# A stage between two graph layers: where the scores come from, which engine scales the last block, and where the branch stands

## The diff under test

The scores are reduced from y times v, with v centred beforehand (its mean over the features subtracted), and then multiplied by the inverse deviation, in place of being reduced from the normalised x. GpSimd's product with v thus waits for the residual sum, and no longer for the normalised chunk. VectorE does the four products of the last block. The range check moves from chunk 5 to 6, and its last reduction ahead of chunk 7. The largest score is found ahead of the branch, between parts of the last normalisations. ScalarE squares as soon as two of a chunk's four tiles are projected, and a root on a spare column stands ahead of the stage. The branches on TensorE and VectorE stand behind the largest score.

```diff
-CHECK = 5
+SCALE = 5
+CHECK = 6
...
         def _(pool):
...
             pool.wait_ge(agg_mm[1], AGG0 + STEPS)
+            pool.wait_ge(v_ready, 1)
             for c in range(NC):
-                if c == INVERT:
-                    pool.wait_ge(z_inv_in, NB * H * 16)
-                    for b in range(NH):
-                        for g in range(NG):
-                            cols = agg[:, g, (NB - 1) * IB + b * HALF:(NB - 1) * IB + (b + 1) * HALF]
-                            nc.gpsimd.tensor_tensor(cols, cols, z_wide[:, g, b * HALF:(b + 1) * HALF], ALU.mult).then_inc(agg_n_ready, 1)
-                pool.wait_ge(res_normed[0], c * TC + TC)
-                x1_c = fifth[:, c * (TC * XW):(c + 1) * (TC * XW)].rearrange("p (t c) -> p t c", c=XW)[:, :, 0:F]
-                nc.gpsimd.tensor_tensor(sq_all[:, c * CH:(c + 1) * CH].rearrange("p (t f) -> p t f", f=F), x1_c,
+                pool.wait_ge(res_ready[0], c + 1)
+                nc.gpsimd.tensor_tensor(sq_all[:, c * CH:(c + 1) * CH].rearrange("p (t f) -> p t f", f=F),
+                                        y_all[:, c * CH:(c + 1) * CH].rearrange("p (t f) -> p t f", f=F),
                                         rows_sb[:, 3, :].unsqueeze(1).to_broadcast([P, TC, F]), ALU.mult).then_inc(prod_ready[0], 1)
...
         def _(pe):
...
-                last.then_inc(y_mm[m], 1)
+                    last.then_inc(y_mm[m], 1)
...
+            def largest_score(m):
+
+                pe.wait_ge(score_max_ready, m + 1)
+                nc.tensor.matmul(ps[0:1, 4, 0:P], score_top[:, 0:1], ident_sb[:, :], start=True, stop=True).then_inc(score_rows_mm, 1)
+                pe.wait_ge(score_top_ready, m + 1)
+                nc.tensor.matmul(ps[:, 5, 0:1], ones[0:1, :], score_top[0:1, 1:2], start=True, stop=True).then_inc(score_top_mm, 1)
...
+            largest_score(0)
             pe.wait_ge(any_bad_ready[0], 1)
...
-            pe.wait_ge(score_max_ready, 1)
-            nc.tensor.matmul(ps[0:1, 4, 0:P], score_top[:, 0:1], ident_sb[:, :], start=True, stop=True).then_inc(score_rows_mm, 1)
-            pe.wait_ge(score_top_ready, 1)
-            nc.tensor.matmul(ps[:, 5, 0:1], ones[0:1, :], score_top[0:1, 1:2], start=True, stop=True).then_inc(score_top_mm, 1)
...
             pe.wait_ge(x1_ready, 1)
+            pe.wait_ge(res_normed[0], NC * TC)
...
         def _(act):
...
             leave(NB - 1, 0)
+            nc.scalar.activation(spare[:, :], eps_col[:, :], ACT.Sqrt)
...
-                act.wait_ge(y_mm[m], c + 1)
                 for t in range(TC):
+                    act.wait_ge(y_mm[m], c * TC + t // 2 * 2 + 2)
...
         # VectorE, residual(m, c)
-                if c >= 2:
-                    scores(m, c - 2)
                 dve.wait_ge(y_normed[m], (c + 1) * TC)
...
                 nc.vector.tensor_reduce(y_sum[:, c * TC:(c + 1) * TC], tiles(chunk(y_all, c)), AX.X, ALU.add).then_inc(res_sum[m], 1)
+                if 1 <= c < NC - 1:
+                    scores(m, c - 1)
                 dve.wait_ge(res_sum[m], c + 1)
...
+            def scaled_scores(m, c):
+
                 dve.wait_ge(res_dev[m], c + 1)
                 nc.vector.reciprocal(ln_stat(1, 2, c), ln_stat(1, 2, c)).then_inc(res_scale[m], 1)
                 dve.wait_ge(res_scale[m], c + 1)
+                dve.wait_ge(score_tick[m], c + 1)
+                col = stat[:, 4, c * TC:(c + 1) * TC]
+                nc.vector.tensor_tensor(col, col, ln_stat(1, 2, c), ALU.mult).then_inc(score_scaled[m], 1)
+
+            def res_normalise(m, c, tiles_of=range(TC)):
+
+                for t in tiles_of:
                     nc.vector.tensor_scalar(x1_tile(c, t), y_tile(c, t), ln_stat(1, 0, c, t), ln_stat(1, 2, c, t), ALU.add, ALU.mult).then_inc(res_normed[m], 1)
...
+            def over_last_z():
+
+                dve.wait_ge(z_inv_in, NB * H * 16)
+                for b in range(NH):
+                    for g in range(NG):
+                        cols = agg[:, g, (NB - 1) * IB + b * HALF:(NB - 1) * IB + (b + 1) * HALF]
+                        nc.vector.tensor_tensor(cols, cols, z_wide[:, g, b * HALF:(b + 1) * HALF], ALU.mult).then_inc(agg_n_ready, 1)
 
             def middle(m):
 
                 for c in range(NC):
                     if m == 0 and c == INVERT:
                         invert(NB - 1)
+                    if m == 0 and c == SCALE:
+                        over_last_z()
                     if m == 0 and c == CHECK:
                         check(0, z_sb[:, :], z_tmp)
-                    residual(m, c)
-                    if c >= 1:
-                        res_normalise(m, c - 1)
                     if m == 0 and c == NC - 1:
                         any_bad_of(0)
+                    residual(m, c)
+                    if 1 <= c < NC - 1:
+                        scaled_scores(m, c - 1)
+                        res_normalise(m, c - 1)
                 scores(m, NC - 2)
+                scaled_scores(m, NC - 2)
+                scores(m, NC - 1)
+                scaled_scores(m, NC - 1)
+                dve.wait_ge(score_scaled[m], NC)
+                nc.vector.tensor_reduce(score_top[:, 0:1], stat[:, 4, :], AX.X, ALU.max).then_inc(score_max_ready, 1)
+                res_normalise(m, NC - 2, (0, 1))
+                dve.wait_ge(score_rows_mm, m + 1)
+                nc.vector.tensor_reduce(score_top[0:1, 1:2], ps[0:1, 4, 0:P], AX.X, ALU.max).then_inc(score_top_ready, 1)
+                res_normalise(m, NC - 2, (2, 3))
+                dve.wait_ge(score_top_mm, m + 1)
+                nc.vector.tensor_scalar(stat[:, 5, 0:1], ps[:, 5, 0:1], 0.0, -1.0, ALU.max, ALU.mult).then_inc(x1_ready, 1)
                 res_normalise(m, NC - 1)
-                scores(m, NC - 1)
-                dve.wait_ge(score_tick[m], NC)
-
+
+            def centred_v():
+
+                link(nc.vector.tensor_reduce(q_range[:, 2:3], rows_sb[:, 3, :], AX.X, ALU.add))
+                link(nc.vector.tensor_scalar(q_range[:, 2:3], q_range[:, 2:3], -1.0 / F, None, ALU.mult))
+                nc.vector.tensor_scalar(rows_sb[:, 3, :], rows_sb[:, 3, :], q_range[:, 2:3], None, ALU.add).then_inc(v_ready, 1)
+
+            centred_v()
             dve.wait_ge(agg_mm[0], AGG0 + STEPS)
...
             middle(0)
             dve.wait_ge(any_bad_ready[0], 1)
             with nc.vector.If(any_bad(nc.vector, 0) > 0):
...
-            nc.vector.tensor_reduce(score_top[:, 0:1], stat[:, 4, :], AX.X, ALU.max).then_inc(score_max_ready, 1)
-            dve.wait_ge(score_rows_mm, 1)
-            nc.vector.tensor_reduce(score_top[0:1, 1:2], ps[0:1, 4, 0:P], AX.X, ALU.max).then_inc(score_top_ready, 1)
-            dve.wait_ge(score_top_mm, 1)
-            nc.vector.tensor_scalar(stat[:, 5, 0:1], ps[:, 5, 0:1], 0.0, -1.0, ALU.max, ALU.mult).then_inc(x1_ready, 1)
```

More of the change, by code:

```diff
@@ L235, in gnn_kernel @@
         prod_ready = [sem(f"prod_ready_{m}") for m in range(2)]
+        score_scaled = [sem(f"score_scaled_{m}") for m in range(2)]
         score_tick = [sem(f"score_tick_{m}") for m in range(2)]
+        v_ready = sem("v_ready")
         score_rows_mm = sem("score_rows_mm")
@@ L383, in _ @@
             z_inv_wide(NB - 1)
-            sp.wait_ge(y_mm[0], NC)
+            sp.wait_ge(y_mm[0], NC * TC)
             sp.wait_ge(any_bad_ready[0], 1)
@@ L389, in _ @@
                 sp.dma_start(adj_in[:, 0, :].rearrange("p (t f) -> p t f", f=F), x[0:IB, :].rearrange("(t p) f -> p t f", p=P)).then_inc(x_again, 16)
-                sp.wait_ge(y_mm[1], NC)
+                sp.wait_ge(y_mm[1], NC * TC)
             with sp.Fori(0, STEPS // RING) as kk:
@@ L635, in _ @@
                     projected(1, c)
-            pe.wait_ge(score_max_ready, 1)
-            nc.tensor.matmul(ps[0:1, 4, 0:P], score_top[:, 0:1], ident_sb[:, :], start=True, stop=True).then_inc(score_rows_mm, 1)
-            pe.wait_ge(score_top_ready, 1)
-            nc.tensor.matmul(ps[:, 5, 0:1], ones[0:1, :], score_top[0:1, 1:2], start=True, stop=True).then_inc(score_top_mm, 1)
+                largest_score(1)
+                pe.wait_ge(x1_ready, 2)
             pe.wait_ge(x1_ready, 1)
+            pe.wait_ge(res_normed[0], NC * TC)
             with pe.Fori(0, NB // 2) as pair:
@@ L817, in _ @@
                 middle(1)
+                act.wait_ge(x1_ready, 2)
             def squares(n, c):
@@ L1162, in residual, with scores @@
                 nc.vector.tensor_reduce(y_sum[:, c * TC:(c + 1) * TC], tiles(chunk(y_all, c)), AX.X, ALU.add).then_inc(res_sum[m], 1)
+                if 1 <= c < NC - 1:
+                    scores(m, c - 1)
                 dve.wait_ge(res_sum[m], c + 1)
                 nc.vector.tensor_scalar(ln_stat(1, 0, c), y_sum[:, c * TC:(c + 1) * TC], -1.0 / F, None, ALU.mult).then_inc(res_mean[m], 1)
-            def res_normalise(m, c):
+            def scores(m, c):
+                if m == 1:
```

(12 more changed lines are left out.)

## The computation

```python
def _L0_gnn_ref(x, adj, W, attn_src, attn_dst, edge_W, edge_b, fuse_W, fuse_b, ln_g, ln_b):
    h = (x @ W.T).reshape(n, H, D)                       # 8 heads of 16
    attn = a_src[:, None, :] + a_dst[None, :, :] + adj[:, :, None] * edge_W[:, 0] + edge_b
    attn = softmax(leaky_relu(where(adj > 0, attn, -inf)), axis=1)
    h_out = einsum('ijh,jhd->ihd', attn, h).reshape(n, H * D)
    y = layernorm(h_out @ fuse_W.T + fuse_b) * ln_g + ln_b
    return relu(y)

def _L1_gnn_ref(inputs, adj, H_v):
    scores = squeeze(inputs @ H_v, -1)
    logits = where(adj != 0, adj * scores[None, :], lowest)
    weights = softmax over the edges of a row
    return weights @ inputs

x = _layernorm(x + _L0_gnn_ref(x, adj, ...))
x = _layernorm(x + _L1_gnn_ref(x, adj, H_v))
```

## The kernel as it stood

| what | us |
|---|---|
| median of 3 runs | 1689.91 (1687.1 to 1691.11) |
| profiled execution, own time | 1688.52 |
| its span | 1686.7 |
| VectorE busy | 1548.7 (92%) |
| ScalarE busy | 1490.4 (88%) |
| TensorE busy | 1421.6 (84%) |
| GpSimd busy | 915.0 (54%) |

### One profiled run, no edit

One profiled execution on the slowest core, in us unless ns is written; L12 is line 12 of the kernel. 1 busy time (PEld: TensorE's weight loads), 2 busy tenths in 40 slices (PEclk: granted clock), 3 DMA queues, 4 the chain that ended last, 5 costly groups with the idle time before them and its releaser, 6 DMA issues.

```text
span 1686.7 us, 37942 instructions
## 1 busy us (share of the span) xinstructions
PE 1421.6 (84%) x13278; PEld 606.3 (36%) x13278; DVE 1548.7 (92%) x1570; ACT 1490.4 (88%) x1542; POOL 915.0 (54%) x673
## 2 busy tenths in 40 slices
PE   5888888888888888888888888888888885799997
PEld 3222222222222222222222222222222234799997
DVE  4999999999999999999999999999999988777865
ACT  2999999999999999999999999999999985768874
POOL 3666666666666667666666676666666743000000
PEclk8799999999999999999999999999999998899998
DMA  5011111111111211111112111111121101988774
GB/s 169 28 52 51 53 52 52 53 52 53 57 50 52 76 50 50 51 52 51 50 51 75 50 50 51 51 51 50 51 75 50 50 27 28 364 273 316 274 274 145
DMA packets 50135, 147.83 MB, mean 88 GB/s; under 512 B 6600, under 2 KB 15304, under 8 KB 50024
## 3 DMA queue, kind: packets, MB, share of 16 engines
q1 hardware_dynamic: 50008, 146.84, 26.2%
q10 hardware_dynamic: 64, 0.13, 0.1%
HBM read 144.26 MB, written 2.69 MB: 87 GB/s over the span
## 4 chain that ended last, share of the span: by engine, by line
DVE 38%; PE 37%; issue 21%; DVEq 2%; ACT 0%; POOL 0%; DMA 0%; SPq 0%; POOLq 0%; ACTq 0%
DVE big L970 35%; PE ps L650 14%; PE ps L528 11%; PE ps L535 5%; PE ps L549 5%; DVEq L968 2%; PE ps L595 1%; DVE fifth L1172 1%; DVEq L970 0%; PE ps L500 0%; POOL big L484 0%; DVE stat L1181 0%; PE ps L508 0%; DMA big<-xT 0%; DVE y_sum L1162 0%
## 5 line engine op out<-in xcount | busy, mean ns | idle before, releaser
L970 DVE SCALAR_TENSOR_TENSOR big<-ps,low_d,fifth 128x1024 f32<-128x1024 f32 x1024 | 1232.4, 1276 | 33.0 <-PE ps L535 31.0
L706 ACT ACTIVATE big<-big,w_exp 128x1024 f32<-128x1024 f32 x1024 | 1152.0, 1144 | 80.3 <-DVE big L970 55.2
L549 PE MATMUL ps<-big,h_tile 128*32 128x256 f32 x8192 | 629.3, 391 | 0.0
L535 PE MATMUL ps<-q_rows,pick_sb 24*128 24x512 bf16 x2048 | 400.1, 387 | 169.0 <-DVE big L970 169.0
L423 POOL TENSOR_TENSOR fifth<-fifth,adj_in 128x1024 f32<-128x1024 f32 x130 | 331.2, 2568 | 377.5 <-DVE fifth L884 377.5
L535 PEld LDWEIGHTS ps<-q_rows,pick_sb 24*128 24x128 bf16 x2048 | 96.3, 91 | 644.4 <-DVE big L970 560.6
L549 PEld LDWEIGHTS ps<-big,h_tile 128*32 128x32 f32 x8192 | 175.5, 108 | 226.7 <-issue 190.6
L430 POOL TENSOR_TENSOR rest<-rest 128x1024 bf16<-128x1024 f32 x130 | 246.7, 1898 | 10.2
L428 POOL TENSOR_TENSOR rest<-adj_in 128x1024 f32<-128x1024 f32 x130 | 246.2, 1894 | 0.0
L650 PE MATMUL ps<-fifth,big 128*128 (+1 forms) x2048 | 231.4, 277 | 2.8 <-DVE big L1221 2.8
L650 PEld LDWEIGHTS ps<-fifth,big 128*128 128x128 f32 x2048 | 231.2, 194 | 2.9 <-DVE big L1221 2.9
(11 more groups left out here) (131 smaller groups left out, 291.7 us busy)
## 6 DMA issues: line engine op xcount, KB each, us to landing
adj_in<-adjT SPq DMA_DIRECT2D x128, 512.0 KB, 3.9
agg<-adjT SPq DMA_DIRECT2D x128, 512.0 KB, 5.3
z_wide<-z_inv_rows SPq DMA_DIRECT2D x32, 128.0 KB, 4.8
big<-xT SPq DMA_DIRECT2D x4, 512.0 KB, 5.6
adj_in<-x SPq DMA_DIRECT2D x4, 512.0 KB, 4.2
out<-big SPq DMA_DIRECT2D x8, 256.0 KB, 5.9
big<-pick SPq DMA_DIRECT2D x1, 512.0 KB, 7.0
q_rows<-part_dram SPq DMA_DIRECT2D x2, 192.0 KB
```

The costliest lines, as they stand in the source:

```text
L535: last = nc.tensor.matmul(z_ps[:, q, b, :], pick_sb[b * HP:b * HP + QT, h, :], q_rows[b * HP:b * HP + QT, ib * IB + b * HALF:ib * IB + (b ...
L549: last = nc.tensor.matmul(acc[c * HP:(c + 1) * HP, g, b, half * QUART:(half + 1) * QUART], h_tile[:, q, g * HG + c, :], weights[:, q, g * ...
L706: nc.scalar.activation(weights[:, q, h, :], weights[:, q, h, :], ACT.Exp, scale=w_exp[:, h:h + 1]).then_inc(weight_ready, 1)
L970: nc.vector.scalar_tensor_tensor(out=weights[:, q, h, :], in0=z_ps[:, q, :, :].rearrange("p b n -> p (b n)"), scalar=low_d[:, bass.ds((jt ...
```

## Measured

Run time stayed within half a per cent, down by 0.21%.

The changed kernel takes 1685.82 us (median of 11 runs, 1684.63 to 1687.23) against 1688.82 for the kernel before: ratio 0.9979, interval 0.9970 to 0.9987, so 3.5 us or 0.2% faster (2.2 to 5.1 us by the interval; the medians themselves differ by 3.0). The profiled execution took 1687.23 us, its span is 1685.4.

What follows compares the result with a forecast made beforehand. VectorE was taken to set the end where the change acts. Start and middle 0.75 us, plus the tail's 4.3 less 0.6 of waiting for GpSimd, gave 4.4 us saved and 1685.5 us, between 1682.5 and 1688.8.

Steps and rivals of the forecast that it cites:

- the start and the middle of the stage: Between the layers, ahead of the tail: an earlier third chunk and a nearly even exchange of work, together 0.75 us saved.
- its tail: From the last mean to the second layer's first mask: 8.0 us in place of 12.3, so 4.3 saved.
- waiting for GpSimd: At the last mean on VectorE: it may wait 0.6 us because GpSimd's product now runs beside it.
- the branch, now behind it, 1.28: VectorE's branch behind the last normalisation: 1.28 us, taken from the gap after the last score reduction before.
- the middle, called even: Normalisation 4.02 to 1.12 saves 2.9; products cost 2.7, small products 0.2 per chunk, check 0.3; shorter GpSimd waits return 0.7.
- The start: Third chunk: squaring by pairs of tiles brings it about 0.5 us earlier; one score reduction (0.69) falls into VectorE's idle time.
- The way to be slower: GpSimd's product holds up VectorE by 1.27 us eight times: 10 us lost against 4.4 gained, 1695.5; chance of slower 0.06.

## Looking back

### Why the prediction was right in its sum and wrong in two terms

The forecast was 1685.5 us from 1689.91, 4.4 us faster; the kernel became 3.5 us faster, to 1685.8, inside the range. The forecast was made of 0.75 us in the start and the middle of the stage and 3.7 in its tail (4.3 less 0.6 of waiting for GpSimd); measured were 3.0 and 0.6. So the tail fell short by 3.1 us and the start and middle gave 2.2 more than forecast, and that these two errors nearly cancel is luck. The forecast time lies even nearer, 0.3 us off, because the median that it started from was 1.1 us above the later one.

**The main cause of the gain is the order of the scores.** With the scores reduced from y, GpSimd's product and the last two normalisations no longer stand between the last mean and the maximum. The order alone, put back in a kernel whose branch jumps over less code, made the time go from 1681.0 to 1685.9 us and the stage 4.7 us longer. The forecast's tail, 8.0 us in place of 12.3, was right in its mechanism but for one term: the squares and root of the last chunk took 2.0 us, reciprocal and product 0.4, the maximum's exchange 2.0, the mask 1.25, as summed.

**The step that failed: "the branch, now behind it, 1.28".** The forecast took the gap that the kernel before showed after its last score reduction and moved it behind the last normalisation. The normalisation and the branch together took 5.95 us (1434.69 to 1440.64), not 2.40: VectorE got its first instruction behind the branch 5.36 us after the jump. That gave 3.55 of the 4.3 us of the tail back. It is a matter of where code lies. With part of the path that is never taken left out, so that the jump spans 97 instructions and not 237, the kernel took 1681.0 us; with 44 instructions that never run added to the kernel before (262 and not 218), it took 1694.2 in place of 1688.6. And the tile loads of the second layer, already running at the jump, seem to make the wait longer: in a single run with them held back it was 2.76 us. So the measured 3.5 us are a gain of 8.2 in the stage (64.05 to 55.83 with the short jump) less a loss of 4.6 (55.83 to 60.47).

That VectorE waits for code is inferred from these runs. The traces list transfers of instructions, none around the short gap of the kernel before but at least one in each long wait, and in four traces (waits of 5.36, 6.47, 2.76 and 5.28 us) the wait ends 1.8 to 1.9 us after the last of them began. They do not list the engine that a transfer is for. The waits agree with the Trainium skill, "Runtime: NRT & Kernel Launch", section "Instruction fetch mechanics": a taken branch whose target is not among the blocks of instructions held by the engine has to fetch it before going on. No run here shows where the blocks begin, so why the target behind 218 instructions was at hand and the one behind 237 was not stays open.

**The second step that was off: the middle, called even, saved 2.5 us.** The forecast put the 2.7 us of the four products, moved to VectorE, against the 2.9 that a normalisation slowed beside GpSimd would get back, and both were about right: the products took 2.4 (1413.21 to 1415.61), the normalisation fell from 4.02 to 1.03. It overlooked that the range check also ran beside GpSimd: in the kernel before its first two operations took 1.37 us each on 128x256, twice the 0.68 of an operation on 128x512. Alone they take 0.28 and 0.43, and the check as a whole went from 3.53 to 1.70 (to the next reciprocal at 1421.98), 1.8 saved. With the products back on GpSimd and the check back beside them, the stage behind the third chunk was 1.5 us longer; the two were not put back one by one. The trace agrees with the Trainium skill, "SBUF — State Buffer", section "Who interferes with whom", which says that VectorE's two-port or two-input operations and GpSimd's share one pair of ports, and that the later one waits for the whole of the other. The remaining 1.0 us or so of the middle was not isolated. Nor does VectorE alone set the end any more at this place: the chain goes through the projection of chunk 6 (6.42 us on TensorE from 1414.55) and ScalarE's root to the reciprocal at 1421.98, and VectorE's check was done only 0.1 us before that.

**The branch's place is a small term.** With the short jump, the branch ahead of the maximum made the stage 0.57 us longer; the times overlap. Behind the maximum it is almost hidden by the first exponential, but only where no wait follows the jump.

**The start** gave the 0.5 us that was forecast: with squaring by pairs of tiles the squares behind the third chunk's projection take 0.64 us of the chain and not 1.15.

**The way to be slower did not happen.** The forecast's fear was that GpSimd's product, started with each residual sum, holds up VectorE by its whole 1.27 us in all eight chunks. It runs beside VectorE's reductions, which keep their 0.69 us. From the third chunk on only the last mean was held: it took 0.63 us of the chain for 0.17, where 0.6 of waiting had been allowed, and ended at 1430.26, as GpSimd's product did (1428.97 to 1430.24).

### What to carry to other kernels

A branch over a long path that is not taken can cost microseconds by the place of its target alone (5.36 us here): do not price it by what the same branch cost at another place, and keep the skipped code short. A burst of loads at the jump probably makes it worse, by one run. An operation that takes longer in a profile than a larger one of its kind may have run beside something; look for the other engine before pricing what a move gives back. Behind the last of a series of chunks, count everything that still stands ahead of the result that others wait for; reducing the scores before the normalisation and putting its factor on the small result shortened the stage by 4.7 us here.

### What the runs showed of the hardware

A jump on VectorE took 0.15 us to the next instruction over 97 instructions (with the branch ahead of the maximum), 0.53 over 218, 5.36 over 237, 6.47 over 262, and in one run 2.76 over the 237 with no tile loads in flight. The view of waits put the 5.36 down to ScalarE (5.1 us), whose first two exponentials had been done for 3.7 us. The view of DMA queues had 8 KB transfers of instructions in each of the long waits, the last beginning 1.8 to 1.9 us before the wait's end, and none around the 0.53. With the short jump the stage ends on ScalarE: from the end of its last root (1432.50) its branch, table load and spare exponential take 2.47 us to the first exponential (1434.97). VectorE's 128x256 operations took 1.37 us beside GpSimd's products and 0.28 and 0.43 without them; a 128x4 mean took 0.61 beside one and 0.16 without.
